# Forward row transform of layer 1: four products of 32 image columns in place of two of 64

## The edit

forward_rows issues, for each channel, four products with 32 image columns as weights, which land on PSUM partitions 0, 32, 64 and 96, in place of two with 64 columns, which land on partitions 0 and 64. The moving basis and its 64 columns, the results and their places, the semaphores and the loops stay as they are. Both callers, the analyse stage and the refine stage, use the function.

```diff
 def forward_rows(pe, psum, x, basis, channels):
 
     for n, c in enumerate(channels):
-        for half in range(2):
-            part = slice(W // 2 * half, W // 2 * half + W // 2)
+        for quarter in range(4):
+            part = slice(W // 4 * quarter, W // 4 * quarter + W // 4)
             last = pe.matmul(psum[part, n * 2 * F:(n + 1) * 2 * F], x[:, c, part], basis[:, :], start=True, stop=True)
     return last
```

## The computation

```python
def _L1_conv_ref(x, weights1, refine_weights1):
    x_ht = dht_2d(x)
    out_ht = spectral_pass(x_ht, weights1, size1, size2)
    x_reconstructed = idht_2d(out_ht)
    mask = (jnp.abs(x - x_reconstructed) > ERR_TH).astype(x.dtype)
    x_refine = x * mask
    x_refine_ht = dht_2d(x_refine)
    out_ht = out_ht + spectral_pass(x_refine_ht, refine_weights1, size1, size2)
    return idht_2d(out_ht)
# layer 1
x = x + _L1_conv_ref(_gn(x), L1_conv_weights1, L1_conv_refine_weights1)
```

## Baseline

| | before |
|---|---|
| median of 3 runs | 3876.09 us (3872.45 to 3878.28) |
| the profiled execution's own time | 3873.3 us |
| its span in the profile | 3871.4 us |
| mean granted TensorE clock | 0.947 |
| PE busy | 3235.5 us (84%), 23384 matmuls |
| PEld busy (weight loads) | 2438.6 us (63%), 23384 loads |
| DVE, ACT, POOL busy | 2850.5, 1414.8, 2362.2 us |
| forward rows in the analyse stage | 2048 matmuls, 2133.3 to 2315.3 us |
| forward rows in the refine stage | 2048 matmuls, 2413.9 to 2746.1 us |

### One profiled run, no edit

The page is one execution under the profiler, slowest core; times in us unless marked ns, Lnnn a source line. Parts: engine busy times, 40 slices in busy tenths (PEclk is TensorE's granted clock), DMA queues, the critical chain, the costliest instruction groups (busy, mean ns, idle before and its releaser), DMA issues. The chain is left out here.

```text
span 3871.4 us, 75188 instructions
## 1 busy us (share of the span) xinstructions
PE 3235.5 (84%) x23384; PEld 2438.6 (63%) x23384; DVE 2850.5 (74%) x4717; ACT 1414.8 (37%) x2349; POOL 2362.2 (61%) x1289
## 2 busy tenths in 40 slices
PE   0089999999999999999997765777638889888896
PEld 0068888888888888888885665555625555445552
DVE  4579999999999999999996654767546546555561
ACT  0043333333333333333331221667124444434442
POOL 0068988998988889898986000444034555555553
PEclk9999999999999999999999777989769999999998
DMA  9623333333333333333333698634843565765647
GB/s 223 149 73 97 89 97 92 93 94 91 98 90 97 90 95 94 92 97 91 98 90 84 254 204 184 152 100 119 145 135 82 130 161 124 192 147 142 162 105 188
DMA packets 600138, 478.12 MB, mean 124 GB/s; under 512 B 104657, under 2 KB 516113, under 8 KB 595089
## 3 DMA queue, kind: packets, MB, share of 16 engines
q1 hardware_dynamic: 596864, 472.57, 49.5%
q10 hardware_dynamic: 3088, 2.90, 0.3%
HBM read 258.28 MB, written 71.30 MB: 85 GB/s over the span
## 5 line engine op out<-in xcount | busy, mean ns | idle before, releaser
L415 POOL TENSOR_TENSOR c_pr<-c_pr 128x1024 f32<-128x1024 f32 x384 | 962.4, 2506 | 31.4 <-DVE c_pr L586 11.8
L586 DVE SCALAR_TENSOR_TENSOR c_pr<-c_p,b3p,c_x0o 128x512 f32<-128x512 f32 x640 | 475.4, 745 | 78.8 <-PE c_p L544 69.2
L1788 PE MATMUL s_pc<-s_gw,s_b 128*128 128x512 f32 x960 | 455.2, 625 | 74.2 <-DMA s_gw<-s_g 61.2
L595 DVE SCALAR_TENSOR_TENSOR c_py<-c_x0o,c_w,c_py 128x512 f32<-128x512 f32 x640 | 476.3, 744 | 25.2 <-ACT c_py L461 24.9
L544 PE MATMUL c_p<-c_yh,w_hi 128*128 128x512 f32 x1152 | 456.5, 396 | 9.1 <-DVE c_pr L586 7.9
L544 PE MATMUL c_p<-c_yl,w_hi 128*128 128x512 f32 x1152 | 455.3, 395 | 0.0
L544 PE MATMUL c_p<-c_yh,w_lo 128*128 128x512 f32 x1152 | 454.4, 394 | 0.0
L1288 POOL TENSOR_TENSOR r_out<-r_x,r_out 128x1024 f32<-128x1024 f32 x64 | 154.1, 2408 | 476.2 <-DVE r_out L1357 476.1
L441 POOL TENSOR_TENSOR c_xl<-c_x,c_xh 128x650 fp32r<-128x650 f32 x128 | 217.7, 1701 | 270.8 <-ACT c_xh L494 270.8
L1788 PEld LDWEIGHTS s_pc<-s_gw,s_b 128*128 128x128 f32 x960 | 184.7, 199 | 307.0 <-issue 239.1
L470 ACT ACTIVATE c_th<-c_to 128x650 fp32r (+1 forms) x128 | 95.9, 749 | 650.4 <-PE c_pf L513 576.7
(11 more groups left out here) (221 smaller groups left out, 6995.3 us busy)
## 6 DMA issues: line engine op xcount, KB each, us to landing
s_gw<-s_g SPq DMA_DIRECT2D x160, 272.0 KB, 5.5
c_x<-in_x_rows_dram SPq DMA_DIRECT2D x256, 160.0 KB, 3.2
c_x0o<-c_x0e SPq DMA_DIRECT2D x256, 130.0 KB, 2.4
st_x<-in_x_dram SPq DMA_DIRECT2D x64, 512.0 KB, 15.6
c_to<-c_te SPq DMA_DIRECT2D x256, 128.0 KB, 2.5
c_xr<-in_x_dram SPq DMA_DIRECT2D x256, 128.0 KB, 2.8
x<-c_out SPq DMA_DIRECT2D x256, 128.0 KB, 2.5
a_x<-x SPq DMA_DIRECT2D x64, 512.0 KB, 7.4
```

Of the source, the lines that this page charges most:

```text
L415: pool.tensor_tensor(PR[:, 2 * k:2 * k + 2, :], PR[:, 2 * k - 2:2 * k, :], PR[:, 2 * k:2 * k + 2, :], ALU.add).then_inc(add_done, 1)
L586: dve.scalar_tensor_tensor(rows(PR[:, k, :] if k < 8 else PL[:, m.s, :]), rows(p3[k % 3][:, :]), t.b3p[:, bass.ds(m.b, 1), k], shifted(m, ...
L595: dve.scalar_tensor_tensor(y, shifted(d, k), w1[:, k:k + 1], y, ALU.mult, ALU.add)\
L1788: ins = pe.matmul(pC[u % 3][:, :], B3[:, kind, quad, :], GW[:, strip_of(u)[1], :, quad:quad + QUADS], start=(quad == 0), stop=(quad == 2))
```

## On the chip

Slower: a run takes 1.9% more time than it did.

| | before | after |
|---|---|---|
| median | 3875.76 us (4 runs, 3872.45 to 3878.28) | 3950.3 us (4 runs, 3944.16 to 3958.31) |
| ratio | | 1.0191, 95% interval 1.0175 to 1.0207 |
| profiled execution, its span | 3873.3, 3871.4 us | 3944.16, 3942.0 us |
| analyse stage, first row product to last column product | 195.5 us | 234.8 us |
| refine stage, the same | 340.1 us | 374.4 us |

The kernel became 1.9% slower. The two stages that hold the changed rows grew by 39.3 and 34.3 us, 73.6 us together, which is all of the 70.6 us by which the profiled span grew.

What follows compares the result with a forecast made beforehand. It took both stages as bound by a round that includes TensorE; 66 us in refine plus 41 to 53 us in analyse, about +112 us, shaded to +104, gave 3980 us, 8 in 10 between 3920 and 4030 us.

Steps and rivals of the forecast that it cites:

- The refine round: Refine stage: one tile's 4.34 us round includes the row burst, so what is added to the burst is added to the round.
- 32 ns a record (a weight load with its matmul) whatever the width: Forward rows: narrower weights make no record cheaper, so doubled records add 66 us in refine, 41 to 53 us in analyse.
- My witnesses: Earlier rows behind 32 ns: 128x32 weights in four groups at 32 ns, 16-column weights in four groups at 35 ns.
- Instruction stalls in the analyse stage "may grow by some us": Analyse stage: PE's waits for its own instructions, 29 us before, may grow by some us.
- A busier PE wins clock back: Analyse stage: a busier PE may win a little clock back; no size given.
- The strongest rival, 16 ns a record and 3870 us: Forward rows: time follows weight columns, four groups overlap, bursts keep their length; ends near 3870 us; within 0.2% had 0.06.
- within 0.2%: Whole kernel: the outcome that its time stays within 0.2% of before, chance 0.06.
- faster: Whole kernel: the outcome that the change makes it faster, chance 0.04.

## Looking back

### Why the prediction had the range and the direction right, but not the cause

The forecast was 3980 us in a range of 3920 to 4030 us, slower; 3950.3 us came. The main cause is the supply of TensorE's program. The change gives TensorE 28 more blocks of 256 instructions and uses each in half the time (2.05 us in place of 4.1 us), and the DMA queue that brings them cannot keep up: its packets start 3.5 us apart at best, 6.1 to 6.5 us apart beside the loads of x, and up to 9.8 us apart beside the loads of weights. The waits for the next block ("issue" in the profile) went from 45.2 to 86.3 us in the analyse stage and from 15.0 to 39.2 us in the refine stage. That is 65 us more, in a kernel that lost 74.5 us. Each of these waits ends 1.2 to 1.8 us after a packet of that queue has landed. With the loads of x cut to an eighth in both stages, and nothing else changed, the same change cost 27.9 us, and most of what the two stages then lost lay beside the loads of weights.

- **The refine round: right.** I read one tile as a round of rows, inverse pairs, copy-out on ACT, subtraction and copy on DVE, and rows again, 4.34 us, with the row burst as a link of it. When the time from the rows to the pairs changed from 1.08 to 0.88 us, the round of an undisturbed tile went to 4.12 us with it. But it became shorter, not longer. In tiles that also compute columns it went from 5.25 to 5.35 us.
- **32 ns a record (a weight load with its matmul) whatever the width: wrong, and the term that carried the sum.** I took 66 us in the refine stage and 41 to 53 us in the analyse stage from it. Sixty-four narrow records took 1.03 us from their start to the start of the columns behind them (rows at 2604.53 us, columns at 2605.56 us), 16 ns each at full clock, and 0.88 us up to the inverse pairs, 14 ns each. The wide ones had taken 30 and 34 ns (32 in 0.96 and in 1.08 us). PE's busy time tells the same: over the rows it rose by 6 us in the analyse stage (90.8 to 97.0 us). My witnesses were bad ones. Records with 32 weight columns at 32 ns streamed 128 columns, not 64; those with 16 weight columns at 35 ns had matmuls of 334 ns median where the rows' have 222 ns for the same 64 columns, so they were held by something else, which no run names. The change halves one dimension and no row halved that one alone.
- **Instruction stalls in the analyse stage "may grow by some us": right in kind, far too small, and the refine stage's were put at nothing.** They grew by 41.1 us in the analyse stage and by 24.2 us in the refine stage. The analyse stage adds up: 41.1 us more issue waits, 9.4 us more PE busy time, 11.2 us less waiting for DVE's sums (13.1 to 1.9 us), together 39.3 us. The page before showed what was needed: 2.26 MB in 138 packets of the instruction queue, and in the analyse stage stalls of up to 4.4 us inside bursts of rows.
- **A busier PE wins clock back: wrong.** The granted clock was 0.73 in the analyse stage as before (0.74), and fell from 0.92 to 0.87 in the refine stage, as bursts behind a stall ran at half clock (64 records in 1.94 us in place of 1.10 us). PE's busy time there rose by 14.4 us, which with 24.2 us of issue waits, less some 4 us of other waits, is its 34.3 us.
- **The strongest rival, 16 ns a record and 3870 us: right in its pace and wrong in its end.** Its time lies in the band "within 0.2%", which had 6 chances in 100; "faster" had 4. It is the better account of the products, and it lacked what the quicker pace asks of the program's supply.

That the range held was luck: two errors offset each other. The products were to take 107 to 119 us more, and PE's busy time over them rose by 6 us in the analyse stage and 2 us in the refine stage; and 65 us of waits for the program came where some us were counted. The Trainium skill, "Runtime: NRT & Kernel Launch", Instruction fetch mechanics, has the engine's program refilled in blocks of 256 instructions by a DMA queue; the trace agrees, with 16.4 KB a packet, stalls 127 and 256 records apart (a record is two instructions), and 16 more packets for 4096 more instructions. The same section calls the cost of crossing a block "mostly hidden"; here it was 86.3 us of a stage of 234.8 us, and the measurement decides. The Trainium skill, "TensorE: Matmul & The Clock Gate", section "Wait — 56ns, not 53.3ns?", says that start-to-start never drops below about 25 ns however small the matmul; the trace does not agree for products that rotate over four column groups (16 ns), and agrees for tiny products in one group (27 ns).

With the loads of x cut the kernel still lost 27.9 us. Of the 34.2 us that its two stages then lost in the profiled runs, 20.2 us lay in the last part of the analyse stage and 9.6 us in the last part of the refine stage, where 2 MB loads of weights run; the part of the analyse stage ahead of them lost 0.7 us. There PE still has more waits for the program (31.5 against 9.0 us), but they take the place of its waits for DVE's sums (26.0 us before the change, 3.0 us after it).

What stays open: no run cut the loads of weights, and none had the narrow products with a program no longer than before, so that the quicker pace and the greater number of blocks are not priced apart. A run with as many instructions as the changed kernel, but at a slow pace, had only 37.8 us of issue waits in the analyse stage, which speaks for the pace. That the packets come later because they share DMA engines with the loads is an inference from the cut of the loads and from the DMA share in the windows.

### What to carry to other kernels

Before splitting small products into more of them, count the program too: multiply the time of one load and matmul pair in a burst by 128, and compare with the distance of the instruction queue's packets in the trace (here 3.5 us in quiet, 6.1 to 6.5 us beside loads of x and up to 9.8 us beside loads of weights). A stall called "issue" in the middle of a burst, a multiple of 256 instructions behind the last one, was that queue here, and the quicker pair made it worse. When a cut shortens a loss, check which wait took its place: a stall can hide in a wait for another engine. Take the price of a record from a row that differs in the one dimension that changes, or call it unknown between bounds.

### What the runs showed of the hardware

- Narrow weights spread over column groups were much quicker than wide ones in one group: at full clock, with 64 streamed fp32 columns, a record took 120 ns with 128x128 weights in one group, 30 to 34 ns with 128x64 in two groups, and 14 to 16 ns with 128x32 in four. A tile's burst of the same work, up to the inverse pairs behind it, was 1.92, 1.08 and 0.88 us. Width and number of groups changed together in these runs.
- A busy PE need not keep its clock. With one group of 128 PE was busy for 291.78 of 292.00 us at a granted clock of 0.50, and with products of one by one between the rows it was busy for 248 of 286 us at 0.50; the kernel before had 0.74 in that stage.
- Blocks of the program arrived 3.5 us apart in quiet and 9.1 us apart beside 2 MB loads of weights, and PE went on 1.2 to 1.8 us after one had landed.
- Two satisfied waits on TensorE shared one instruction, and such instructions started 0.106 us apart. A product record of one weight column and one streamed column took 27 ns, more than a narrow record of real work in four groups.
